# Multiplies into an unread bank in TensorE's pauses, in a cross-attention and quantized FFN kernel

**Profile.** The page is one execution under the profiler, slowest core; times in us unless marked ns, Lnnn a source line. Parts: engine busy times, 40 slices in busy tenths (PEclk is TensorE's granted clock), DMA queues, the critical chain, the costliest instruction groups (busy, mean ns, idle before and its releaser), DMA issues.

```text
span 487.0 us, 7202 instructions
## 1 busy us (share of the span) xinstructions
PE 356.6 (73%) x2108; PEld 248.5 (51%) x2108; DVE 378.4 (78%) x698; ACT 304.2 (62%) x445; POOL 223.6 (46%) x193
## 2 busy tenths in 40 slices
PE   2987957988988984389999999999200000699997
PEld 1766647977878874134444433333000000488886
DVE  5999586899999998736565479999988888666651
ACT  2677667476675762435455499999849996624310
POOL 4777520788778776200000057777748775000000
PEclk9999995555555555579999999999755555699999
DMA  8860062454434511100000023330604200234332
GB/s 326 336 239 0 3 169 96 129 164 140 145 116 129 172 43 43 43 0 0 0 0 0 1 97 162 129 130 1 251 7 148 110 1 0 86 112 150 129 129 86
DMA packets 27654, 48.98 MB, mean 101 GB/s; under 512 B 17968, under 2 KB 19696, under 8 KB 26096
## 3 DMA queue, kind: packets, MB, share of 16 engines
q1 hardware_dynamic: 27632, 48.73, 28.8%
HBM read 33.98 MB, written 14.75 MB: 100 GB/s over the span
## 4 chain that ended last, share of the span: by engine, by line
PE 31%; DVE 28%; ACT 15%; issue 11%; DMA 6%; POOL 5%; SPq 2%; DVEq 1%; ACTq 0%; POOLq 0%
PE psum L1015 15%; PE psum L1048 13%; POOL head_gain L562 5%; ACT arena L803 5%; DMA arena<-x 4%; DVE arena L1259 4%; ACT arena L829 4%; DVE umax L1413 4%; DVE gsmax L1438 3%; DVE sumsq L1264 2%; DVE wg_area L1443 2%; DVE xmax L1311 2%; DVE floor_n L1244 2%; ACT arena L808 2%; ACT wg_area L815 1%
## 5 line engine op out<-in xcount | busy, mean ns | idle before, releaser
L607 POOL TENSOR_TENSOR arena<-arena,wg_area 128x1024 int32 x24 | 56.7, 2364 | 100.7 <-DVE wg_area L1443 100.7
L979 PE MATMUL psum<-arena 128*128 128x66 f32 x256 | 71.6, 427 | 8.2 <-DVE arena L1259 4.8
L979 PEld LDWEIGHTS psum<-arena 128*128 128x128 f32 x256 | 62.6, 328 | 15.3 <-DVE arena L1259 9.1
L1015 PE MATMUL psum<-arena,wu_parts 128*128 (+1 forms) x288 | 65.9, 380 | 4.3 <-ACT arena L800 3.5
L1048 PE MATMUL psum<-wd_parts,arena 128*128 128x256 f16 x576 | 64.6, 276 | 4.4 <-DVE arena L1556 4.4
L1015 PE MATMUL psum<-arena,wg_area 128*128 (+1 forms) x288 | 64.5, 388 | 3.3 <-DVE arena L1398 3.3
L1048 PEld LDWEIGHTS psum<-wd_parts,arena 128*128 128x128 f16 x576 | 57.0, 99 | 12.1 <-issue 4.7
L866 PE MATMUL psum<-ident,red 128*128 128x128 f32 x6 | 2.5, 410 | 70.5 <-DVE red L1376 54.0
L1406 DVE TENSOR_REDUCE gmax<-arena (+1 forms) x24 | 29.3, 1220 | 27.8 <-ACT arena L787 27.8
L1015 PEld LDWEIGHTS psum<-arena,wu_parts 128*128 128x128 f16 x288 | 27.0, 98 | 42.6 <-ACT arena L800 9.2
L1015 PEld LDWEIGHTS psum<-arena,wg_area 128*128 128x128 f16 x288 | 28.6, 100 | 39.0 <-issue 6.6
(11 more groups left out here) (146 smaller groups left out, 787.8 us busy)
## 6 DMA issues: line engine op xcount, KB each, us to landing
arena<-running_max SPq DMA_DIRECT2D x16, 512.0 KB, 3.8
up_spill<-arena SPq DMA_DIRECT2D x4, 1536.0 KB, 5.1
arena<-up_spill SPq DMA_DIRECT2D x4, 1536.0 KB, 6.8
arena<-x SPq DMA_DIRECT2D x8, 512.0 KB, 5.9
arena<-ctx_t SPq DMA_DIRECT2D x4, 1024.0 KB, 7.5
arena<-ctx_nat SPq DMA_DIRECT2D x16, 256.0 KB, 4.8
x_spill<-arena SPq DMA_DIRECT2D x8, 512.0 KB, 2.7
arena<-x_spill SPq DMA_DIRECT2D x8, 512.0 KB, 4.1
```

Source lines behind the costliest of these rows:

```text
L607: pool.tensor_tensor(int_pair(c, j), int_pair(c, j), sigq[j], ALU.mult).then_inc(gs_ready, 1)
L979: last = pe.matmul(o, decay[s][:, place(h) * SEQ + half * P:place(h) * SEQ + (half + 1) * P], v_aug[v // PAIR][:, v % PAIR, 0, h, :], star ...
L1015: last = pe.matmul(bank[ft][:, :], parts[:, wp, k, ft * P:(ft + 1) * P], chunk_xq(c, xp, k), start=(n == 0 and k == 0), stop=(n == 2 and k ...
```

**Old kernel.**

| | before |
|---|---|
| time, median of 3 | 489.35 us |
| the profiled execution's own time | 488.75 us |
| its span | 487.0 us |
| TensorE matmul (PE) busy | 356.6 us, 73%, 2108 matmuls |
| VectorE (DVE) busy | 378.4 us, 78% |
| ScalarE (ACT) busy | 304.2 us, 62% |
| GpSimd (POOL) busy | 223.6 us, 46% |
| chain that ended last | PE 31%, DVE 28%, ACT 15% |
| gate projection's matmuls (L1015, x288) | 64.5 us busy |
| last product's matmuls (L1048, x576) | 64.6 us busy |

**Task.**

```python
def _parallel_stabilized(qh, kh, vh, ig, fg):        # 4 heads of 64
    log_fg = jax.nn.log_sigmoid(fg)
    cs = jnp.cumsum(log_fg, axis=2)
    log_fg_mat = jnp.where(ltr, cs - jnp.swapaxes(cs, 2, 3), -jnp.inf)
    log_D = log_fg_mat + jnp.swapaxes(ig, 2, 3)
    max_log_D = jnp.max(log_D, axis=-1, keepdims=True)
    D = jnp.exp(log_D - max_log_D)
    C = jnp.einsum('bhsd,bhtd->bhst', qh, kh) / jnp.sqrt(jnp.float32(DH)) * D
    normalizer = jnp.maximum(jnp.abs(jnp.sum(C, axis=-1, keepdims=True)), jnp.exp(-max_log_D))
    return jnp.einsum('bhst,bhtd->bhsd', C / (normalizer + EPS), vh)
...
def _L0_ffn_ref(x, w_gate, w_up, w_down):
    x = act_qdq(x)                                   # 16 bits, one scale for the whole tensor
    up = act_qdq(x @ lpbq_dequant(w_up).T)           # weights: 4 bits in blocks of 32
    gate = act_qdq(x @ lpbq_dequant(w_gate).T)
    sig = fixed_qdq_u16(jax.nn.sigmoid(gate))
    gate = act_qdq(gate * sig)
    o = act_qdq(gate * up)
    return o @ lpbq_dequant(w_down).T
...
x = x + _L0_xattn_ref(_layernorm(x), ctx, ctx, ...)   # x, ctx: (16, 256, 256) f32
x = x + _L0_ffn_ref(_layernorm(x), w_gate, w_up, w_down)   # 256 -> 768 -> 256
```

**Patch.** A helper `keep_busy(count)` issues matmuls of f16 weights (128x128 by 128x512) into bank 6, which nothing reads at that time. It is called 16, 6 and 3 times ahead of the transposes of the last three batches, 3 times after them, 10 times between the spread of x's maximum and the first projection, and 10 times on each side of the spread of o's maximum, the first of these after the 21st of the 24 partial maxima. The wait for the split weights moves ahead of the last transposes, which are taken out of the loop's tail and written out.

```diff
--- before.py
+++ after.py
@@ -55,6 +55,7 @@
 STRIPS = 3 * FF * HID // (P * HID)
 W_PARTS = BATCH - UNROLL
 W_LAG = UNROLL
+SPARE_BANK = 6
 MASK_LAG = 3
 W_PART = STRIPS * HID // W_PARTS
 QMAX16 = 2.0 ** 15 - 1.0
@@ -859,6 +860,11 @@
         def _(pe):
             pe.wait_ge(consts_set, 1)
 
+            def keep_busy(count):
+
+                for _ in range(count):
+                    pe.matmul(bank[SPARE_BANK][:, :], wd_parts[:, 0, 0, 0:P], wd_parts[:, 0, 0:2, :].rearrange("p k n -> p (k n)"), start=True, stop=True)
+
             def spread_column(i, local, count, everywhere, columns=1, home=7):
 
                 pe.wait_ge(local, count)
@@ -1000,7 +1006,12 @@
                 lagging(lambda n, v: weighted_sum(n, v, 1), 0, b, u)
                 lagging(xn_transposes, 3, b, u)
 
-            over_batches(pe, step3, 3)
+            over_batches(pe, step3)
+            pe.wait_ge(w_parts, 9)
+            for n, count in ((BATCH - 3, 16), (BATCH - 2, 6), (BATCH - 1, 3)):
+                keep_busy(count)
+                xn_transposes(n, n % UNROLL)
+            keep_busy(3)
 
             def project(parts, sem_name, evac_name):
 
@@ -1020,7 +1031,7 @@
             gate_of = project(wg_parts, g_psum, g_evac)
             up_of = project(wu_parts, u_psum, u_evac)
             spread_column(1, red_x, 1, all_x)
-            pe.wait_ge(w_parts, 9)
+            keep_busy(10)
             pe.wait_ge(xnt_ready, BATCH)
             pe.wait_ge(xq_ready, 1)
             gate_of(0)
@@ -1051,7 +1062,10 @@
                         last.then_inc(y_psum, 1)
 
             pe.wait_ge(gs_scale_step, 1)
+            pe.wait_ge(omax_done, CHUNKS * FP - 3)
+            keep_busy(10)
             spread_column(5, red_o, 1, all_o)
+            keep_busy(10)
             pe.wait_ge(u_evac, CHUNKS * FP)
             pe.wait_ge(op_ready, 1)
             down(0, 0, 0, FT // 2)
```

**Outcome.** Change in run time: -0.83%.

| | before | after |
|---|---|---|
| time, median of 6 runs each on one chip | 489.0 us | 484.76 us |
| lowest and highest | 488.03, 489.68 | 484.39, 486.35 |
| profiled execution's own time; its span | 488.75; 487.0 us | 484.88; 483.2 us |
| TensorE matmul busy | 356.6 us, x2108 | 370.3 us, x2166 |
| first projection, 288 matmuls | 64.50 us | 62.32 us |

The ratio is 0.9917, with an interval of 0.9903 to 0.9931: the kernel became faster, by about 4.1 us (489.0 x 0.0083; the difference of the medians is 4.24 us). The 58 added multiplies make TensorE 13.7 us busier (370.3 - 356.6), and the kernel is shorter.

A forecast was written before the change was run, and what follows sets the result against it. TensorE was taken to bound the kernel where the change acts. The terms 2.2 + 0.6 + 1.7 + 0.1 = 4.6 us, less 0.15 for overruns, turn 489.35 into 484.9 us, within 483.4 to 487.6.

The forecast's parts named there:

- Projection, forecast 2.2 us: First projection: it begins on the lower clock level for some 4.4 us at half rate, so 2.2 us are to be had.
- Last product, forecast 1.7 us: Last product: the clock rises about 3.4 us after its start, so 1.7 us are to be had.
- Shorter transposes and spread in front of the projection, forecast 0.6 us: In front of the first projection: at the upper level the transposes and the maximum's spread shorten, which gives 0.6 us.
- Shorter spread in front of the product, forecast 0.1 us: In front of the last product: the shorter spread of the maximum gives 0.1 us.
- Multiplies that overrun a pause, forecast 0.15 us: In the pauses that take the added multiplies: those that overrun a pause cost 0.15 us.
- Which multiplies pay: Before the projection: first 16 raise the clock at about 192.7 us; it may fall; 22 more restore it before 209.42.
- The way to the other side: Clock not back at the projection's start; ten multiplies, 4.3 us in a 3.32 us pause, delay it 1.0: 490.4 us; slower 0.05.

**Why the prediction was right.**

The forecast was 484.9 us, within 483.4 to 487.6; the time is 484.76 us. The gain was forecast as 4.45 us and is 4.24 us by the medians, 4.1 us by the ratio. **The main cause is TensorE's granted clock at the start of the two long stages that TensorE bounds.** It was at 1.2 GHz there and is at 2.4 GHz now, and a stage loses half of each microsecond that it works at the lower level: the first projection went from 64.50 to 62.32 us and the last product from 64.64 to 63.04 us. The proof is the same kernel with the same 58 multiplies narrowed from 512 to 64 columns: 489.17 us against 488.86 us of the kernel before (ratio 1.0, 0.9988 to 1.0012), its projection at 63.89 and its product at 64.39 us, both begun at the granted clock of 0.50. So neither the instructions as such nor the moved wait and order made the gain. The sizes also rest on luck: the forecast took its 4.4 and 3.4 us at the lower level from one execution, and other executions show 3.2 to 5.75 us and 2.8 to 4.2 us for the same stages.

Point by point:

- **Projection, forecast 2.2 us.** It began at 209.42 us and the clock rose near 213.84 (0.79 in the mean of 213 to 215 us), 4.42 us, of which half is 2.21. Measured 64.50 - 62.32 = 2.18 us. With the 38 multiplies in front of the projection alone it was 62.32 us too, and the kernel took 487.06 us (ratio 0.9958).
- **Last product, forecast 1.7 us.** Measured 64.64 - 63.04 = 1.60 us. With only ten multiplies behind the last maximum's spread, and none elsewhere, the product took 63.04 us and the kernel 486.73 us against 488.59 (ratio 0.9962, or 1.9 us).
- **Shorter transposes and spread in front of the projection, forecast 0.6 us.** From the transposes of batch 12 to the projection's start it is 21.64 us instead of 22.25, so 0.61 us, and 21.62 us with the first 16 left out. It is not sure to come: with the same 38 multiplies but none at the end, the clock was low when the last transposes and the spread ran, and the stretch took 22.42 us.
- **Shorter spread in front of the product, forecast 0.1 us.** It did not come: the spread took 0.48 us after (0.45 before), since the clock was still at 0.50 when it ran. Where the clock did rise ahead of it, in the traced execution with only the twenty multiplies around this spread, it took 0.32 us and the product started 4.77 us after the spread's start instead of 4.89. This miss of 0.1 us and the next, of 0.15 us the other way, nearly cancel in the sum, which is luck.
- **Multiplies that overrun a pause, forecast 0.15 us.** None in the profiled execution after; the projection waited 1.17 us for VectorE. Where only the front part was kept and the clock had fallen again near 201.9 us, the overrun was about 0.2 us.
- **Which multiplies pay: right in part.** The forecast put the rise from the first 16 multiplies near 192.7 us, held that the clock might fall just when the next transposes come, and let the 22 further ones bring it back by making TensorE nearly continuously busy. It rose near 190.3, fell near 197.1, 0.2 us ahead of the transposes, and was back near 200.5 us, after which TensorE was busy for only 5.09 of the 8 us from 201 to 209 and kept the upper level. What failed is the share of the early groups: the 0.1 us of the shorter spread needed the ten ahead of it to raise the clock, and they did not (0.50 up to 410.69 us, when they ended). With the first 16 and these ten left out the kernel took 484.45 us (four runs, ratio 0.9906) and lost nothing. The ten ahead of the spread alone gave 488.71 us against 488.59 (ratio 0.9998): the clock rose near 413.0, fell near 416.4 in the pause, and the product began at 419.08 on the lower level and lasted 65.06 us.
- **The way to the other side** needed a clock still low when the projection begins, and ten multiplies of 4.3 us in a pause of 3.32. It came about in part with the 38 multiplies in front of the projection alone, where the last ten took 3.87 us and delayed the projection by 0.2 us; but the clock was up near 208.6, ahead of the projection at 209.17, and the projection's 2.2 us were saved all the same.

The half-rate account holds over all nine stages that began low in the profiled executions. Low time is the time from a stage's start to the rise, worked out from the stretch in which the clock's mean lies between its levels:

| kernel | stage | low time | length | length less the shortest | half of low time |
|---|---|---|---|---|---|
| before | projection | 4.4 us | 64.50 us | 2.18 us | 2.2 us |
| twenty around the last spread | projection | 3.3 us | 63.95 us | 1.63 us | 1.7 us |
| ten behind the last spread | projection | 4.4 us | 64.48 us | 2.16 us | 2.2 us |
| 64 columns | projection | 3.2 us | 63.89 us | 1.57 us | 1.6 us |
| ten ahead of the last spread | projection | 5.75 us | 65.15 us | 2.83 us | 2.9 us |
| before | product | 3.3 us | 64.64 us | 1.60 us | 1.65 us |
| 64 columns | product | 2.8 us | 64.39 us | 1.35 us | 1.4 us |
| ten ahead of the last spread | product | 4.2 us | 65.06 us | 2.02 us | 2.1 us |
| 38 in front of the projection alone | product | 3.85 us | 64.91 us | 1.87 us | 1.9 us |

With the clock up at the start the projection took 62.32 us in all three executions and the product 63.04 us in all four. The means without are 64.39 us (five executions) and 64.75 us (four), so the change is worth 2.1 + 1.7 us at the two stages, and 0.6 us in front of the first where it comes: 4.4 us, beside 4.24 us of the medians.

The Trainium skill, "TensorE: Matmul & The Clock Gate", Part 1, says of the rise that "The HW doesn't count instructions"; the runs agree, since 58 narrow multiplies raised nothing where 58 wide ones did. The same section says that the same kernel can need a different number of matmuls for the rise from run to run; here the product's low time alone went from 2.8 to 4.2 us between executions in which nothing of use preceded it.

What stays open: with only the twenty multiplies around the last maximum's spread, 5 of 12 runs took 488.2 to 488.9 us, as long as the kernel before, and 7 took 486.0 to 486.8. Only one of the fast ones has a trace; in it the clock rose during the first ten, so that the second ten took 2.32 us and left a pause of 2.29 us ahead of the product. That the clock rose with the ten ahead of the spread and fell again before or inside the product in the five, as it did in the traced execution with those ten alone, fits. So does it that the nine runs without them held no such cluster (485.94 to 487.91). But it is argued and not shown. The single run of 486.35 us of the whole change has no trace either; its mean granted clock was 0.799, that of the other five 0.802 to 0.806.

**What to carry to other kernels.**

Where a long TensorE-bound stage follows a pause, look at the granted clock in its first microseconds: half of the time that it works at the lower level can be had by wide multiplies into an unread bank, if they fit into the pause and reach up to the stage's start. Put them last: ten wide ones right ahead of the last product brought all of its gain, and ten that ended about 6 us ahead of it brought nothing. Leave a margin: with only the ten right ahead of it, the rise came 0.1 us ahead of the product in the traced execution. And judge by many runs, since the same front multiplies gave a stretch of 21.64 us in one execution and 22.42 in another. Check on the time line that the stage still waits for its data (1.17 and 0.49 us in the changed kernel) and not for the added work; TensorE's busy share rises with such a change and says nothing of the gain.

**What the runs showed of the hardware that was not expected.**

- Uninterrupted work does not raise the clock after a fixed time. The first ten multiplies ahead of the last spread ran 4.42 us without a pause (406.27 to 410.69 us) at the granted clock of 0.50 and it did not rise; in the kernel with only the twenty multiplies around that spread, the same ten saw the rise 2.7 us after their start (407.79 to 410.5, ten in 3.66 us). Projections that began low worked 3.2 to 5.75 us before the rise.
- The fall is as variable: it came 4.0 us after the last matmul in front of the projection (193.06 to 197.1 us), and 1.8 us after it with the ten ahead of the spread alone (414.64 to 416.4 us). In the pause behind the up projection it came 5.4 us after the last matmul in the changed kernel (341.9 to 347.3 us) and 2.3 us after it in the kernel without the first 16 and without the ten ahead of the last spread (341.7 to 344.0 us). With the 38 front multiplies alone it came only 0.2 us after a matmul (201.58 to 201.8 us), with the clock up through the pauses of 3.11 and 2.03 us before: the last pause alone does not decide it. A pause of 2.29 us in front of the product did not bring it down in the execution with only the twenty multiplies around the last spread.
- A busy TensorE isn't one that gets the upper level. In the attention stage of the kernel before, it was busy 91.95 us of 101 us, mostly in f32 matmuls of 66 columns, and the clock stayed at its lower level throughout:

```profile
80.00:181.00 101.00, 91.95 (x391) 0.50 0.44 130
```
